# A gated cross-attention and expert kernel: weighted sums issued in pairs in the steps with projections

## The chip, the cores and the metric

The kernel runs on one core of a Trainium2 chip. The metric is device time in microseconds (us) of one execution. The median of 3 runs of the kernel before is 1040.38 us (1039.39 to 1043.51).

## The reference, cut to what matters

The input x is 32 batches of 100 rows of 256 numbers, the context 32 batches of 361 rows of 256. First there is cross-attention with 16 heads of 16 numbers each, then a feed-forward part with a shared MLP and 16 experts, of which each row takes two. The change touches only the attention:

```python
Qn = layernorm(Q, g_pre, b_pre); Kn = layernorm(K, g_pre, b_pre)
q = (Qn @ Wq.T).reshape(B, LQ, H, DH_Q)
k = (Kn @ Wk.T).reshape(B, LK, H, DH_Q)
v = (V @ Wv.T).reshape(B, LK, H, DH_V)
L = jnp.clip(jnp.einsum('bqhd,bkhd->bhqk', q, k) / TEMP, -10000.0, 10000.0)
A = softmax(L, axis=-1)
O = jnp.einsum('bhqk,bkhd->bqhd', A, v).reshape(B, LQ, DIM_O)
O = layernorm(O, g_ln, b_ln)
O = O + gelu(O @ Wo.T)
x = x + tanh(g_xattn[0]) * O
```

## The kernel before, in words

The function `attention` works on one batch per step, as a pipeline over batches. In step t of TensorE's program (line 1120) four batches are in work:

- batch t+3: its normalised x and context are transposed (zT, nT0, nT1: lines 971 and 979) and projected to q, k and v (Q, K0, K1: line 987; V0, V1, V2: line 998). q and k then go out to memory and come back stacked by DMAs of SyncE (SP), three steps ahead of their use.
- batch t+1: sixteen score products, one a head, for the row maxima only (M0 to M15, `scores_for_max`, line 1014). They alternate between two PSUM banks. VectorE reduces each bank to a maximum (`maximum`, line 689). Product h waits until the maximum of product h-2 is taken. `transpose_max` (mT0, mT1: line 1078) brings the negated maxima of eight heads into row form, ScalarE copies them and GpSimd (POOL) writes them into the stacked q.
- batch t: six score units (S0 to S5, `score_unit`, line 1024), each 8 heads by a third of the keys. There is one pair of PSUM banks for them, so unit u waits until ScalarE has taken the exponential of unit u-1 (`exps`, line 842). The exponentials (`probs`) have two buffers; exponential u waits for weighted sum u-2. The weighted sums (W0 to W5, `weighted`, line 1057) multiply a unit's exponentials with v. Each has 8 products, two records each, and its outputs are 32 partitions high at offsets 0, 32, 64 and 96, so four column tiles of TensorE are used in turn. All other products use 100 or more columns. W5 completes the batch.
- batch t-1: VectorE copies the sums out of PSUM (`take_sums`, line 695), TensorE transposes them (OT, `transpose_o`, line 1084), VectorE divides, ScalarE and POOL apply the layernorm, TensorE transposes the result (oT, line 1092), ScalarE copies it (`take_o_ln`, line 894) and TensorE projects it (OP, `project_o`, line 1100), which waits for that copy.

Every engine has one queue, written out by hand, and executes it in order. Transposes and projections share a ring of three PSUM banks (`PER`, line 300, `NR`, line 302), used in a fixed order; an item waits until the item three places ahead of it has been taken out. OT so waits for zT, which VectorE takes with `affine_x` (qnT, line 645).

TensorE's order in a step that has all four batches is: M0 zT nT0 S0 M1 nT1 OT M2 mT1 W0 M3 Q S1 M4 K0 M5 W1 M6 S2 K1 M7 W2 S3 M8 V0 M9 V1 M10 mT0 W3 S4 M11 V2 oT M12 W4 S5 M13 OP M14 W5 M15.

VectorE's order (line 735) at the start of a step is: copy of the sums, qnT (two halves), maximum 0, minus_max and its spread, maximum 1, division, maxima 2 and 3, the statistics of O and of the next context, maximum 4 and so on. ScalarE's order (line 912) at the end of a step is: exponential 3, v of V0, normalisation of the next batch, the copy of mT0, exponential 4, the copies of V1 and V2 (`take_values`, line 869), o_lnT, exponential 5, the copy of OP.

Steps -3 to -1 have projections and no scores of batch t, steps 0 to 28 have both, steps 29 to 32 have no projections; step 31 has an order of its own (`last_scores`, line 1108).

Of the kernel before, what the change touches and what calls it, by code (L numbers as in the profile page):

```python
# [11 lines left out]
B, LQ, LK, D = 32, 100, 361, 256  # L12
H, DH = 16, 16
KH = D // 128
# [279 lines left out]
def attention(nc, ins, m):  # L294
# [10 lines left out]
    with ExitStack() as ctx:  # L305
# [13 lines left out]
        norm = pair("ctx_over_std", [128, KT, D])  # L319
# [102 lines left out]
        def has(b):  # L422
            return 0 <= b < B
# [21 lines left out]
        with nc.Block() as block:  # L445
# [519 lines left out]
            def _(pe):  # L965
# [5 lines left out]
                def transpose_x(b):  # L971
                    pe.wait_ge(norm_done, b + 1)
                    free_bank("zT", b)
                    for k in range(KH):
                        last = nc.tensor.transpose(bank_of("zT", b)[:, k * LQ:(k + 1) * LQ],
                                                   zq[b % 2][:, k * 128:(k + 1) * 128], m.ident[0:LQ, 0:LQ])
                    last.then_inc(filled_by("zT", b), 1)

                def transpose_ctx(name, b, src, k):
                    free_bank(name, b)  # L980
                    for t in range(KT):
                        last = nc.tensor.transpose(bank_of(name, b)[:, KOFF[t]:KOFF[t] + KN[t]],
                                                   src[0:KN[t], t, k * 128:(k + 1) * 128],
                                                   m.ident[0:KN[t], 0:KN[t]])
                    last.then_inc(filled_by(name, b), 1)
# [28 lines left out]
                def scores_for_max(b, h, clips):  # L1014
                    if h == 0:
                        pe.wait_ge(qt_loaded[b % 4], copies(b // 4 + 1))
                        pe.wait_ge(kt_loaded[b % 4], copies(b // 4 + 1))
                    if 8 * b + h // 2:
                        pe.wait_ge(max_emptied[h % 2], 8 * b + h // 2)
                    k, g, i = h // HH, h % HH // 2, h % 2  # L1020
                    nc.tensor.matmul(mring[i][0:LQ, 0:LK], qt[b % 4][ALL, 2 * g + k, i, :], kt[b % 4][ALL, 2 * g + k, :],  # L1021
                                     start=True, stop=True).then_inc(max_filled[i], 1)

                def score_unit(b, u, clips):


                    k, t = u // KT, u % KT
                    w = b % 4
                    if t == 0:
                        pe.wait_ge(mrow_done, 2 * b + k + 1)  # L1030
                    if b == B - 1 and u == 1:
                        for i in range(2):
                            pe.wait_ge(max_emptied[i], 8 * B)
                    elif b == B - 1 and u > 1:
                        pe.wait_ge(exp_done, 6 * b + u - 1)
                    elif 6 * b + u:
                        pe.wait_ge(exp_done, 6 * b + u)
                    keys = slice(KOFF[t], KOFF[t] + KN[t])

                    def product(g, rows, start, stop):  # L1040
                        bank = score_banks(b, u)[0:KN[t], g // 2, g % 2 * 2 * LQ:(g % 2 + 1) * 2 * LQ]
                        return nc.tensor.matmul(bank, kt[w][rows, 2 * g + k, keys], qt[w][rows, 2 * g + k, :, :],  # L1042
                                                start=start, stop=stop, skip_group_check=clips)

                    if not clips:
                        for g in range(4):
                            last = product(g, slice(0, 128), True, True)
                    else:
                        for g in range(4):
                            last = product(g, ALL, g % 2 == 0, True)  # L1050
                        last.then_inc(raw_done, 1)
                        pe.wait_ge(clipped, 6 * b + u + 1)
                        for g in range(4):
                            last = product(g, MAX, False, True)
                    last.then_inc(scores_done, 1)
# [28 lines left out]
                def transpose_o(b):  # L1084
                    pe.wait_ge(sums_taken, b + 1)
                    free_bank("OT", b)
                    for g in range(HG):
                        last = nc.tensor.transpose(bank_of("OT", b)[0:LQ, 128 * g:128 * g + 128], sums[:, g, :],
                                                   m.ident[:, :])
                    last.then_inc(filled_by("OT", b), 1)  # L1090
# [17 lines left out]
                def last_scores(t, clips):  # L1108
# [8 lines left out]
                        weighted(t, u)  # L1117
                    project_o(t - 1)

                def step(t, clips):  # L1120
                    p, x, s, o = has(t + 3), has(t + 1), has(t), has(t - 1)
                    if t == B - 1:
                        last_scores(t, clips)
                        return
                    if x:
                        scores_for_max(t + 1, 0, clips)
                    if p:
                        transpose_x(t + 3)
                        transpose_ctx("nT0", t + 3, norm[(t + 3) % 2], 0)
                    if s:  # L1130
                        score_unit(t, 0, clips)
                    if x:
                        scores_for_max(t + 1, 1, clips)
                    if p:
                        transpose_ctx("nT1", t + 3, norm[(t + 3) % 2], 1)
                    if o:
                        transpose_o(t - 1)
                    if x:
                        scores_for_max(t + 1, 2, clips)
                    if s:  # L1140
                        transpose_max(t, 1)
                    if s:
                        weighted(t, 0)
                    if x:
                        scores_for_max(t + 1, 3, clips)
                    if p:
                        project("Q", t + 3, m.wq, qnT, range(KH), LQ, ["zT"])
                    if s:
                        score_unit(t, 1, clips)
                    if x:  # L1150
                        scores_for_max(t + 1, 4, clips)
                    if p:
                        project("K0", t + 3, m.wkc, cT, [0], LK, ["nT0", "nT1"])
                    if x:
                        scores_for_max(t + 1, 5, clips)
                    if s:
                        weighted(t, 1)
                    if x:
                        scores_for_max(t + 1, 6, clips)
                    if s:  # L1160
                        score_unit(t, 2, clips)
                    if p:
                        project("K1", t + 3, m.wkc, cT, [1], LK, [])
                    if x:
                        scores_for_max(t + 1, 7, clips)
                    if s:
                        weighted(t, 2)
                        score_unit(t, 3, clips)
                    if x:
                        scores_for_max(t + 1, 8, clips)  # L1170
                    if p:
                        project_v(t + 3, 0)
                    if x:
                        scores_for_max(t + 1, 9, clips)
                    if p:
                        project_v(t + 3, 1)
                    if x:
                        scores_for_max(t + 1, 10, clips)
                        transpose_max(t + 1, 0)
                    if s:  # L1180
                        weighted(t, 3)
                        score_unit(t, 4, clips)
                    if x:
                        scores_for_max(t + 1, 11, clips)
                    if p:
                        project_v(t + 3, 2)
                    if o:
                        transpose_o_ln(t - 1)
                    if x:
                        scores_for_max(t + 1, 12, clips)  # L1190
                    if s:
                        weighted(t, 4)
                        score_unit(t, 5, clips)
                    if x:
                        scores_for_max(t + 1, 13, clips)
                    if o:
                        project_o(t - 1)
                    if x:
                        scores_for_max(t + 1, 14, clips)
                    if s:  # L1200
                        weighted(t, 5)
                    if x:
                        scores_for_max(t + 1, 15, clips)
# [789 lines left out]
```

## Time and profile before

| what | value |
|---|---|
| median of 3 runs | 1040.38 us |
| the profiled execution's own time | 1041.86 us |
| span of its instructions | 1039.8 us |
| TensorE (PE) busy | 963.4 us, 93% |
| VectorE (DVE) busy | 649.9 us, 63% |
| GpSimd (POOL) busy | 568.6 us, 55% |
| ScalarE (ACT) busy | 506.3 us, 49% |
| mean granted TensorE clock | 0.972 |

PE is TensorE's matmul, PEld its weight load. The attention fills about 23 to 605 us of the span, the steps 0 to 28 about 60 to 563 us. In the timeline every row is one instruction or a run of equal ones: start, length, engine, line, what is written and read, the count, and in brackets the engine's idle time just ahead of it and what released it. The ends of TensorE's products are modelled, so distances between starts are the safer reading. A row with x2 gives the start of the first and the time to the end of the second.

### The profile page before, as it was taken

The numbers are of one execution on the slowest core, as the hardware profiler recorded it, in microseconds if no ns is written. First come the engines' busy times: TensorE is split into PE (matmuls) and PEld (weight loads), VectorE is DVE, ScalarE is ACT, GpSimd is POOL, SyncE is SP. The second block draws the span as 40 slices with busy tenths as digits, with TensorE's granted clock in tenths as the row PEclk, the third lists the DMA queues.
The fourth block names the chain that finished last, engine by engine and source line by source line (L and its number), as shares of the span: only waits on it lengthen the run. The fifth ranks groups of instructions, "written<-read, shape, count | busy, mean of one in ns | idle before, by whom it ended". The sixth has DMA issues, their size and how long they took to land. (4 is left out here: it accounts for less than half of the span.)

```text
span 1039.8 us, 21251 instructions
## 1 busy us (share of the span) xinstructions
PE 963.4 (93%) x7512; PEld 653.1 (63%) x7512; DVE 649.9 (63%) x1958; ACT 506.3 (49%) x934; POOL 568.6 (55%) x871
## 2 busy tenths in 40 slices
PE   5889999999999999999999838999889999999993
PEld 2557777777777777777776526666556566566552
DVE  4777777878787878787877656898513323323321
ACT  0556767676767676767675437676211211211210
POOL 0445656565756565656564442565704655655654
PEclk9999999999999999999999877999999999999996
DMA  6445443444344434444444002221124455665522
GB/s 201 131 123 135 118 128 108 130 124 125 108 127 120 131 107 125 125 126 117 115 121 132 18 24 79 65 80 37 49 94 96 90 129 111 119 146 122 113 52 21
DMA packets 109533, 109.75 MB, mean 106 GB/s; under 512 B 41192, under 2 KB 96384, under 8 KB 109434
## 3 DMA queue, kind: packets, MB, share of 16 engines
q1 hardware_dynamic: 77280, 99.79, 34.8%
q0 software_dynamic: 30720, 7.92, 5.5%
q8 instruction: 58, 0.95, 0.4%
q10 hardware_dynamic: 1434, 0.75, 0.3%
q14 instruction: 41, 0.34, 0.1%
HBM read 70.60 MB, written 44.71 MB: 111 GB/s over the span
## 5 line engine op out<-in xcount | busy, mean ns | idle before, releaser
L692 DVE TENSOR_REDUCE score_max<-max_ring 100x1 f32<-100x361 f32 x512 | 265.7, 526 | 116.1 <-PE max_ring L1021 115.7
L545 POOL TENSOR_TENSOR q_stacked<-minus_max_T,quarter_rows_bf 32x800 bf16<-32x800 bf16 x64 | 97.1, 1518 | 185.3 <-ACT minus_max_T L885 185.3
L847 ACT ACTIVATE probs<-scores 121x800 f32<-121x800 f32 x189 | 158.0, 836 | 37.3 <-PE scores L1042 35.4
L1021 PE MATMUL max_ring<-k_stacked,q_stacked 96*100 96x361 bf16 x512 | 166.2, 330 | 5.5 <-DVE score_max L692 4.9
L1724 POOL DMA_INDIRECT out<-y,output_row x64 | 126.7, 1980 | 26.1 <-issue 26.1
L1815 ACT ACTIVATE expert_silu<-gate_psum 128x500 f32<-128x500 f32 (+1 forms) x48 | 28.1, 586 | 202.0 <-PE up_psum L1762 170.3
L1072 PE MATMUL sum_bank<-probs,v 120*32 120x100 f32 (+1 forms) x3072 | 106.4, 256 | 5.6 <-ACT probs L847 5.2
L1042 PE MATMUL scores<-q_stacked,k_stacked 128*121 128x200 bf16 x756 | 101.6, 257 | 0.0
L1072 PEld LDWEIGHTS sum_bank<-probs,v 120*32 120x32 f32 (+1 forms) x3072 | 63.6, 109 | 58.6 <-ACT probs L847 36.2
L1008 PE MATMUL ring<-wv,ctx_over_std_T 128*120 128x256 f32 (+1 forms) x384 | 97.7, 378 | 0.0
L1702 POOL TENSOR_TENSOR expert_carrier<-eps 1x1 f32<-1x1 f32 x94 | 34.7, 468 | 107.8 <-DVE y L1835 46.2
L1783 PE MATMUL down_psum<-expert_down,hidden 128*125 128x256 f32 (+1 forms) x384 | 88.5, 387 | 3.1 <-issue 3.1
L1762 PE MATMUL gate_psum<-rows_T,expert_gate 128*128 128x500 f32 x192 | 90.0, 591 | 0.8 <-ACT rows_T L1807 0.8
L993 PE MATMUL ring<-ctx_over_std_T,key_weight_centered 128*128 128x361 f32 x256 | 89.7, 474 | 0.0
L1021 PEld LDWEIGHTS max_ring<-k_stacked,q_stacked 96*100 96x100 bf16 x512 | 63.5, 124 | 39.5 <-issue 19.3
L1783 PEld LDWEIGHTS down_psum<-expert_down,hidden 128*125 128x125 f32 (+1 forms) x384 | 73.6, 192 | 21.7 <-issue 5.4
L1042 PEld LDWEIGHTS scores<-q_stacked,k_stacked 128*121 128x121 bf16 x756 | 73.8, 135 | 15.3 <-issue 14.7
L1008 PEld LDWEIGHTS ring<-wv,ctx_over_std_T 128*120 128x120 f32 (+1 forms) x384 | 67.8, 183 | 9.9
L1846 DVE TENSOR_TENSOR hidden<-expert_silu,up_psum 128x500 f32<-128x500 f32 x32 | 21.6, 675 | 76.4 <-ACT expert_silu L1815 76.4
L1762 PE MATMUL up_psum<-rows_T,expert_up 128*128 128x500 f32 x128 | 58.9, 582 | 0.0
L1835 DVE TENSOR_TENSOR y<-down_psum,row_weight 125x512 f32<-125x512 f32 x32 | 22.1, 691 | 54.0 <-PE down_psum L1783 54.0
L993 PEld LDWEIGHTS ring<-ctx_over_std_T,key_weight_centered 128*128 128x128 f32 x256 | 45.8, 193 | 15.4 <-issue 0.5
(213 smaller groups left out, 1777.5 us busy)
## 6 DMA issues: line engine op xcount, KB each, us to landing
k_stacked<-k_rows SPq DMA_DIRECT2D x96, 180.5 KB, 3.4
k_rows<-k_hi_and_lo SPq DMA_DIRECT2D x32, 361.0 KB, 3.1
ctx_raw<-in_ctx SPq DMA_DIRECT2D x32, 360.0 KB
q_stacked<-q_of_pairs_rows SPq DMA_DIRECT2D x96, 100.0 KB, 2.8
expert_rows_weighted<-zeros SPq DMA_DIRECT2D x16, 503.9 KB
rows<-expert_rows_weighted SPq DMA_DIRECT2D x16, 503.9 KB
q_of_pairs_rows<-q_of_pairs SPq DMA_DIRECT2D x32, 200.0 KB, 1.9
expert_gate<-in_w_gate SPq DMA_DIRECT2D x16, 352.0 KB, 5.7
```

What stands on the lines that cost most here:

```text
L545: nc.gpsimd.tensor_tensor(qt[b % 4][MAX, slots(k), :, :], mT[MAX, :].unsqueeze(1).to_broadcast([32, HH, LQ]) .rearrange("p (g i) q -> p g ...
L692: nc.vector.reduce_max(mx[b % 2][:, h:h + 1], mring[h % 2][0:LQ, 0:LK], axis=X).then_inc(max_emptied[h % 2], 1)
L847: nc.scalar.activation(probs[u % 2][0:KN[u % KT], :, :].rearrange("p (c h) q -> p c (h q)", c=2), score_banks(b, u)[0:KN[u % KT], :, 0:4 * ...
L993: last = nc.tensor.matmul(bank_of(name, b)[:, i * n:(i + 1) * n], w[:, k, mt * 128:(mt + 1) * 128], src[:, k, :], start=k == 0, stop=k == ...
L1008: last = nc.tensor.matmul(bank_of(name, b)[0:KN[t], at:at + D], cT[:, k, KOFF[t]:KOFF[t] + KN[t]], m.wv[:, k, :], start=k == 0, stop=k == ...
L1021: nc.tensor.matmul(mring[i][0:LQ, 0:LK], qt[b % 4][ALL, 2 * g + k, i, :], kt[b % 4][ALL, 2 * g + k, :], start=True, stop=True).then_inc(ma ...
L1042: return nc.tensor.matmul(bank, kt[w][rows, 2 * g + k, keys], qt[w][rows, 2 * g + k, :, :], start=start, stop=stop, skip_group_check=clips)
L1072: last = nc.tensor.matmul(ob[32 * g:32 * g + 32, group * LQ:(group + 1) * LQ], v[b % 4][0:KN[t], t, 4 * group + g, :], probs[u % 2][0:KN[t ...
L1702: nc.gpsimd.tensor_tensor(carrier[:, i:i + 1], m.eps[0:1, 0:1], m.eps[0:1, 0:1], ALU.add)
L1724: nc.gpsimd.indirect_dma_start(out=out_rows, out_offset=bass.IndirectOffsetOnAxis(ap=at_f[s][:, t:t + 1], axis=0), in_=y[s][:, t, :], in_o ...
L1762: last = nc.tensor.matmul(bank[:, 0:CAP], wt[:, k, 128 * f:128 * f + 128], xT[s][:, k, :], start=k == 0, stop=k == KH - 1)
L1783: last = nc.tensor.matmul(dn[i][0:RN, j, :], hid[s][0:FN[f], f, t * RN:(t + 1) * RN], w[s][2][0:FN[f], f, :], start=f == 0, stop=f == NF - 1)
```

## The change

TensorE's program gets a second step function, used wherever batch t+3 and batch t both exist (steps 0 to 28). It issues the same instructions in another order: M0 zT nT0 S0 M1 nT1 OT M2 mT1 M3 Q S1 M4 K0 M5 W0 W1 M6 S2 K1 M7 S3 M8 V0 M9 V1 M10 mT0 W2 W3 S4 M11 V2 oT M12 S5 M13 OP M14 W4 W5 M15. No other engine's program changes, nor any wait.

```diff
+                def dense_step(t, clips):
+                    scores_for_max(t + 1, 0, clips)
+                    transpose_x(t + 3)
+                    transpose_ctx("nT0", t + 3, norm[(t + 3) % 2], 0)
+                    score_unit(t, 0, clips)
+                    scores_for_max(t + 1, 1, clips)
+                    transpose_ctx("nT1", t + 3, norm[(t + 3) % 2], 1)
+                    if has(t - 1):
+                        transpose_o(t - 1)
+                    scores_for_max(t + 1, 2, clips)
+                    transpose_max(t, 1)
+                    scores_for_max(t + 1, 3, clips)
+                    project("Q", t + 3, m.wq, qnT, range(KH), LQ, ["zT"])
+                    score_unit(t, 1, clips)
+                    scores_for_max(t + 1, 4, clips)
+                    project("K0", t + 3, m.wkc, cT, [0], LK, ["nT0", "nT1"])
+                    scores_for_max(t + 1, 5, clips)
+                    weighted(t, 0)
+                    weighted(t, 1)
+                    scores_for_max(t + 1, 6, clips)
+                    score_unit(t, 2, clips)
+                    project("K1", t + 3, m.wkc, cT, [1], LK, [])
+                    scores_for_max(t + 1, 7, clips)
+                    score_unit(t, 3, clips)
+                    scores_for_max(t + 1, 8, clips)
+                    project_v(t + 3, 0)
+                    scores_for_max(t + 1, 9, clips)
+                    project_v(t + 3, 1)
+                    scores_for_max(t + 1, 10, clips)
+                    transpose_max(t + 1, 0)
+                    weighted(t, 2)
+                    weighted(t, 3)
+                    score_unit(t, 4, clips)
+                    scores_for_max(t + 1, 11, clips)
+                    project_v(t + 3, 2)
+                    if has(t - 1):
+                        transpose_o_ln(t - 1)
+                    scores_for_max(t + 1, 12, clips)
+                    score_unit(t, 5, clips)
+                    scores_for_max(t + 1, 13, clips)
+                    if has(t - 1):
+                        project_o(t - 1)
+                    scores_for_max(t + 1, 14, clips)
+                    weighted(t, 4)
+                    weighted(t, 5)
+                    scores_for_max(t + 1, 15, clips)
+
                 def step(t, clips):
                     p, x, s, o = has(t + 3), has(t + 1), has(t), has(t - 1)
+                    if p and s:
+                        dense_step(t, clips)
+                        return
```

## Rows read from the trace of the kernel before

**Rows 1.** The page, busy time, share of the span and instructions of TensorE.
```profile
PE 963.4 (93%) x7512; PEld 653.1 (63%) x7512; DVE 649.9 (63%) x1958; ACT 506.3 (49%) x934; POOL 568.6 (55%) x871
```

**Rows 2.** Windows of step 0 and steps 1 to 27: length, busy by engine, clock, DMA.
```profile
60.40:83.20 22.80, 18.79 (x188) 13.69 (x188) 15.87 (x40) 11.79 (x22) 6.59 (x10) 0.93 0.46 119
83.20:307.10 223.90, 221.22 (x2393) 161.76 (x2394) 175.74 (x521) 153.29 (x300) 139.52 (x234) 1.00 0.44 121
307.10:548.00 240.90, 238.13 (x2576) 174.13 (x2576) 189.26 (x561) 165.13 (x323) 150.27 (x252) 1.00 0.44 120
```

**Rows 3.** Timeline of TensorE: OT in steps 1, 28 and 29.
```profile
83.21 0.62 PE L1088 MATMUL ring<-ident,sums 128*100 128x128 f32 x4 [0.32 <-DVE qnT L649]
...
548.04 0.61 PE L1088 MATMUL ring<-ident,sums 128*100 128x128 f32 x4 [0.20 <-DVE qnT L649]
...
564.58 0.64 PE L1088 MATMUL ring<-ident,sums 128*100 128x128 f32 x4
```

**Rows 4.** Timeline of TensorE in one step: M15 M0, OT, mT1, W0, M3, Q; V2, M13, OP, M14, W5, M15 M0.
```profile
408.22 0.63 PE L1021 MATMUL max_ring<-k_stacked,q_stacked 96*100 96x361 bf16 x2
...
410.36 0.61 PE L1088 MATMUL ring<-ident,sums 128*100 128x128 f32 x4 [0.20 <-DVE qnT L649]
...
410.99 0.30 PE L1081 MATMUL ring<-ident,minus_max_spread 100*128 100x100 f32 x1
411.22 0.55 PE L1072 MATMUL sum_bank<-probs,v 121*32 121x100 f32 x16
411.70 0.36 PE L1021 MATMUL max_ring<-k_stacked,q_stacked 96*100 96x361 bf16 x1
411.89 1.03 PE L993 MATMUL ring<-qnT,wq 128*128 128x100 f32 x8
...
421.52 1.03 PE L1008 MATMUL ring<-wv,ctx_over_std_T 128*120 128x256 f32 x4
...
423.67 0.32 PE L1021 MATMUL max_ring<-k_stacked,q_stacked 96*100 96x361 bf16 x1
423.83 1.03 PE L1104 MATMUL ring<-wo,o_lnT 128*100 128x256 f32 x4
424.70 0.32 PE L1021 MATMUL max_ring<-k_stacked,q_stacked 96*100 96x361 bf16 x1
424.95 0.55 PE L1072 MATMUL sum_bank<-probs,v 120*32 120x100 f32 x16
425.43 0.63 PE L1021 MATMUL max_ring<-k_stacked,q_stacked 96*100 96x361 bf16 x2
```

**Rows 5.** Timeline of VectorE: maxima 14 and 15, copied sums, qnT, maximum 1.
```profile
407.85 0.53 DVE L692 TENSOR_REDUCE score_max<-max_ring 100x1 f32<-100x361 f32 x1 [0.49 <-PE max_ring L1021]
408.61 0.53 DVE L692 TENSOR_REDUCE score_max<-max_ring 100x1 f32<-100x361 f32 x1 [0.24 <-PE max_ring L1021]
409.06 0.56 DVE L697 COPY sums<-sum_bank 128x400 f32<-128x400 f32 x1
409.55 0.66 DVE L649 TENSOR_SCALAR qnT<-ring,gain_offset_pre 128x100 f32<-128x100 f32 x2
...
410.84 0.52 DVE L692 TENSOR_REDUCE score_max<-max_ring 100x1 f32<-100x361 f32 x1
```

**Rows 6.** Timeline of ScalarE: exponential 4, v, o_lnT and the copy of OP.
```profile
421.90 0.84 ACT L847 ACTIVATE probs<-scores 120x800 f32<-120x800 f32 x1
422.64 0.83 ACT L875 ACTIVATE v<-ring,std 120x256 f32<-120x256 f32 x2
423.35 0.35 ACT L824 ACTIVATE o_lnT<-ring 128x200 f32<-128x200 f32 x1
...
424.90 0.39 ACT L824 ACTIVATE o_projection<-ring 100x256 f32<-100x256 f32 x1 [0.19 <-PE ring L1104]
```

**Rows 7.** Timeline of TensorE in step 0: M2 and W5.
```profile
64.88 0.36 PE L1021 MATMUL max_ring<-k_stacked,q_stacked 96*100 96x361 bf16 x1 [2.99 <-DVE score_max L692]
...
80.60 0.55 PE L1072 MATMUL sum_bank<-probs,v 120*32 120x100 f32 x16 [0.62 <-ACT probs L847]
```

## Prediction

> **What bounds the kernel now.** I first read the page's busy shares: TensorE is busy for 93% of the span [rows 1], so moves in its queue look as if they must pay directly. The windows say where the change acts and at what clock: from 83 to 548 us TensorE's granted clock is 1.00, the upper level of 2.4 GHz, and only in step 0 (60 to 83 us) is it 0.93 [rows 2]. Third, the timeline, one instruction per step: the transposes of the sums (OT, line 1088) start at 83.21 in step 1, at 548.04 in step 28 and at 564.58 in step 29 [rows 3]. The first two are 27 periods apart: (548.04 - 83.21) / 27 = 17.22 us, with no step that stands out. So one step, read closely, stands for all.
>
> In what follows M0 to M15 are the sixteen score products for the maxima, S0 to S5 the score units and W0 to W5 the weighted sums (16 records each). In TensorE's timeline of one step [rows 4] I look at distances between starts, since ends are modelled. Two places show that TensorE does not set the pace alone. OT starts with 0.20 us of idle put down to VectorE's qnT [rows 3, 4]. M15 starts at 408.22, its maximum at 408.61, then VectorE's copy of the sums at 409.06 and the two qnT halves at 409.55, which end at 410.21; OT follows at 410.36 [rows 4, 5]. **M15 to OT is 2.14 us and every link of it is VectorE's in its program order.** The second: o_lnT (ScalarE) ends at 423.35 + 0.35 = 423.70, and the output projection (OP) that needs it starts at 423.83 [rows 4, 6]. M13 starts 0.16 ahead of OP, the normal distance, so this wait costs nothing yet, but it has no slack: W4, issued between M12 and S5, is what fills the time.
>
> **What it removes: three entries and three exits.** M14 to W5 is 0.25 where M13 to OP is 0.16: entering a weighted sum costs 0.09. W0 to M3 is 0.48, the sum itself; M3 to Q is 0.19 instead of 0.16: leaving it costs 0.03, and about 0.01 more ahead of a score unit [rows 4]. I take 0.13 for entry and exit together. Six sums in six places become three pairs, which saves 3 x 0.13 = 0.39 us a step if TensorE is never made to wait and the join within a pair costs nothing. No pair stands in the trace. The bounds of a join are 0.13 (as dear as leaving and entering again) and, below nothing, -0.03 (the exit part of the 0.48 that I may have counted into the sum). I take 0: the nearest rows are the 16 products inside a sum, which run at 0.48 / 16 = 0.03 us each with the same column tiles. Over three pairs and 28 steps the ends are -2.5 and +10.9 us.
>
> The Trainium skill, TensorEngine Tiling (Array Packing), section Key Properties, says that changing the tiling mode drains TensorE, while different tiles of a mode run side by side. The entry of 0.09 in the rows agrees; by that rule alone the change pays its 0.39 a step, and this is the first rival below.
>
> **What it moves, part one: M3 loses its cover.** M3 may only start when VectorE has reduced M1's bank (same buffer parity). That maximum starts at 410.84 and ends at 411.36 [rows 5], behind the qnT halves and maximum 0, so it keeps its distance from OT. W0 stood between mT1 (410.99) and M3 (411.70) and covered it. Without W0, TensorE would be ready at 410.99 + 0.23 - 0.09 = 411.13 [rows 4]. How long after its maximum can a product start? Maximum 14 ends at 407.85 + 0.53 = 408.38 and M0, the second of the pair at 408.22, starts at 408.22 + 0.63 - 0.32 = 408.53: 0.15 [rows 4, 5]. So M3 starts at 411.51: **a new stall of 0.38 us**. W0's work is not lost, it is done later beside W1. That later place delays S2 and the exponential 2, but S3 is now ahead of W2, so exponential 3 is sooner; I find no third stall up to V2. V2 then starts at 421.52 - 0.26 (two joins) + 0.38 = 421.64, which is 0.12 late against OT.
>
> **Part two: OP loses its cover.** TensorE's own way from V2 to OP is 423.83 - 421.52 = 2.31 with W4 in it, and 2.31 - 0.48 - 0.13 = 1.70 without. ScalarE's way is this: V2 ends at 421.64 + 1.03 = 422.67; ScalarE takes a result 0.04 after its modelled end (OP 423.83 + 1.03, its copy at 424.90 [rows 4, 6]), so v is copied at 422.71; that ScalarE is free by then I take from its order: what stands ahead (exponential 4, at 421.90 now) hangs on V0, mT0 and S4, none of which comes more than the same 0.12 later, and V0 sooner, so 422.76 would be the worst. From that copy to OP it takes 423.83 - 422.64 = 1.19 [rows 4, 6], whatever TensorE does: OP at 423.90, where TensorE alone would be there at 421.64 + 1.70 = 423.34. **A second new stall, 0.56 us.**
>
> **Part three: M15 is pushed back.** W4's 0.48 now lies between OP and M15. That is already in the count (the work of W4 is neither added nor removed), but it decides what can't be caught up: M15 gates the VectorE leg of 2.14 us, so the time lost ahead of it goes whole into the period. TensorE's M0, transposes, S0 and M1 still lie inside that leg, as now. M0's small wait for maximum 14 (0.15) is gone, but only inside the same leg, so it is worth nothing.
>
> **Nothing else.** No DMA, no ScalarE, VectorE or GpSimd instruction is added, removed or moved, and the ring of three banks is filled in the same order. SP and POOL queues see their inputs (q, k, minus_max_T) shifted by some 0.1 to 0.3 us inside a step of 17; k and q are wanted three steps later. W0 waits for the copied sums later than now, hence more loosely.
>
> **The sum.** Per step -0.39 + 0.38 + 0.56 = +0.55 us: a period of 17.77. From the OT of step 1 to that of step 29 there are 28 such legs: +15.4 us. Step 0 has no OP; there W5 waited 0.62 us for exponential 5 [rows 7], and S5 comes sooner without W4 ahead of it. TensorE gains at most that wait; I take -0.4. Total +15.0. Against the profiled execution, 1041.9 us (span 1039.8 and about 2 around it), that is 1056.9; the median of the three runs shown is 1.5 lower, so I forecast 1055.4. What this kernel's measurement can tell from no change is about 0.5%, 5 us.
>
> **The rivals.** *A, faster: the switches were the price and TensorE is the bound.* If ScalarE and VectorE run ahead more than I think, neither M3 nor OP stalls and the step loses 0.39: -10.9 - 0.4, so 1029. For it: 93% busy, and entries that cost 0.09 each. Against it: it needs o_lnT some 0.6 us sooner, with the copies of v between it and V2. Chance 0.10.
>
> *B, no change: only M3 stalls.* Were o_lnT ready by 423.2, the step would move by -0.39 + 0.38 = -0.01: 1040. For it: exponential 4 and the other ScalarE work come sooner. Against it: V2's own end, which nothing brings forward. Chance 0.09.
>
> *C, slower still: a join costs a switch.* Then the pair W0, W1 and the pair W2, W3 delay V2, and W4, W5 delay M15, by 0.13 each: 1055.4 + 10.9 = 1066. It decides if the 17th product of a pair starts over 0.1 us late. For it: the second sum reads other probabilities and another v tile. Against it: the 16 products inside a sum change weights every time at 0.03. Chance 0.06.
>
> *D, slower: the clock falls.* Stalls of 0.38 and 0.56 a step come on top of the 0.20 at OT. In step 0, one of whose pauses lasts 2.99 us [rows 7], the granted clock was 0.93 [rows 2]; 7% of the 17.0 us that TensorE is busy in a step (221.22 of 223.90 us for 13 steps [rows 2]) would be 1.2 a step, 33 in all: 1088. As none of the new pauses is near that one, chance 0.02. The Trainium skill, TensorE: Matmul & The Clock Gate, section A second HAM failure mode, tells of a kernel in which short idles between groups of products made the clock swing; the rows at 1.00 here, with such idles in every step, do not show it.
>
> **How the numbers follow.** My forecast has 0.73. Its own terms move it: M3 0.05 sooner or later (1.4 us), o_lnT 0.1 either way (2.8), a partly paid join (up to 5). That makes 1050 to 1062; to hold 8 in 10 with rivals left out I widen it to 1046 to 1063. Slower by over 0.5%: 0.73 + 0.06 + 0.02, less 0.01 for an outcome of mine under 1045.6, gives 0.80. Same: 0.09 + 0.01 = 0.10. Faster: 0.10.
>
> **What would show it.** In the changed kernel the period from OT to OT is 17.7 to 17.8 (A: 16.8, B: 17.2, C: 18.2). mT1 to M3 is 0.52, with TensorE's idle ahead of M3 put down to VectorE's score_max. V2 to OP is 2.26, with idle ahead of OP put down to o_lnT. OP to M15 is 0.87 + 0.25 + 0.48 + 0.48 = 2.08 against 1.60, and M15 to OT stays 2.14. A pair takes 0.96 from its first product to the next instruction. I am wrong if OP follows M13 by 0.16, or if M15 to OT shrinks: then VectorE was not the fixed leg that I read.

## The result and the profile after

The changed kernel takes 1046.37 us (median of 9 runs, 1045.12 to 1053.22) against 1040.38 us (9 runs, 1038.1 to 1044.66). The ratio is 1.0062, 95% interval 1.004 to 1.0085: slower, by some 6 us, where 15 were forecast. Its profiled execution took 1047.69 us with a span of 1045.6, 5.8 over the span before.

The transposes of the sums (OT), one a step, show where the time lies. This is TensorE's timeline of the changed kernel in steps 1, 28 and 29, to be read against [rows 3]:

```profile
84.62 0.61 PE L1088 MATMUL ring<-ident,sums 128*100 128x128 f32 x4 [0.32 <-DVE qnT L649]
...
556.75 0.62 PE L1088 MATMUL ring<-ident,sums 128*100 128x128 f32 x4 [0.33 <-DVE qnT L649]
573.37 0.65 PE L1088 MATMUL ring<-ident,sums 128*100 128x128 f32 x4
```

From step 1 to step 28 it is now 472.13 us, before 464.83: +7.3 over 27 periods. A period is 17.50 us (two of them are 17.29), and was 17.21 (one of them, from 152 us on, was 17.35, so it is not quite as the prediction has it, that no step stands out). Step 0 was 0.8 shorter. The rest is not the change's: step 0 began 2.2 us later (M0 at 62.46 against 60.26), and from the OT of step 29 to the end it is 472.2 us against 475.2. Over all traces of this study, whose code is the same there, that last stretch was 470.7 to 477.9 us long. So I compare orders by their period, which repeats to 0.01 or 0.02 us but for a few odd steps in some traces, and use the times as a check.

One step of TensorE's timeline in the changed kernel, to be read against [rows 4]: V2, M13, OP, M14, the pair W4 W5, M15 with M0, and then OT, mT1 and M3 of the next step:

```profile
410.60 1.03 PE L1008 MATMUL ring<-wv,ctx_over_std_T 128*120 128x256 f32 x4
...
412.14 0.32 PE L1021 MATMUL max_ring<-k_stacked,q_stacked 96*100 96x361 bf16 x1
412.79 1.11 PE L1104 MATMUL ring<-wo,o_lnT 128*100 128x256 f32 x4 [0.32 <-ACT o_lnT L824]
413.73 0.32 PE L1021 MATMUL max_ring<-k_stacked,q_stacked 96*100 96x361 bf16 x1
413.98 0.89 PE L1072 MATMUL sum_bank<-probs,v 120*32 120x100 f32 x32
414.80 0.51 PE L1021 MATMUL max_ring<-k_stacked,q_stacked 96*100 96x361 bf16 x2
...
416.94 0.62 PE L1088 MATMUL ring<-ident,sums 128*100 128x128 f32 x4 [0.33 <-DVE qnT L649]
...
417.57 0.30 PE L1081 MATMUL ring<-ident,minus_max_spread 100*128 100x100 f32 x1
418.01 0.36 PE L1021 MATMUL max_ring<-k_stacked,q_stacked 96*100 96x361 bf16 x1
```

In the same step, ScalarE's o_lnT ahead of OP and VectorE's maximum 1 ahead of M3:

```profile
412.40 0.34 ACT L824 ACTIVATE o_lnT<-ring 128x200 f32<-128x200 f32 x1
```
```profile
417.43 0.53 DVE L692 TENSOR_REDUCE score_max<-max_ring 100x1 f32<-100x361 f32 x1
```

OP now stands with 0.32 us of idle put down to ScalarE's o_lnT, in every step. M13 (412.14) to OP (412.79) is 0.65 instead of 0.16, though V2 to OP fell from 2.31 to 2.19. OP to M15 is 2.01 (1.60 before), of which the pair takes 0.82. M15 to OT is 2.14, as before. mT1 to M3 is 0.44, and a free TensorE needs 0.14. The profile records no idle ahead of M3; that it waits for maximum 1 is read from that maximum's end, 417.43 + 0.53 = 417.96, 0.05 ahead of M3.

There is one stall that I had not counted. TensorE and, below it, VectorE and GpSimd some us further on in the changed kernel:

```profile
425.32 1.03 PE L1008 MATMUL ring<-wv,ctx_over_std_T 128*120 128x256 f32 x4
426.18 0.32 PE L1021 MATMUL max_ring<-k_stacked,q_stacked 96*100 96x361 bf16 x1
426.52 0.28 PE L1081 MATMUL ring<-ident,minus_max_spread 100*128 100x100 f32 x1
```
```profile
425.16 0.73 DVE L686 TENSOR_SCALAR minus_max_spread<-minus_max 100x8 f32<-100x8 f32 x1
425.80 0.58 DVE L666 SCALAR_TENSOR_TENSOR k_hi_and_lo<-ring,key_offset,k_hi_and_lo 128x361 bf16<-128x361 f32 x1
```
```profile
425.13 0.73 POOL L571 TENSOR_TENSOR o_gained<-o_norm,gain_ln 100x256 f32<-100x256 f32 x1
```

M10 to mT0 is 0.34 instead of 0.16. mT0 takes over the ring bank that VectorE empties with k_lo for K1; that ends at 425.80 + 0.58 = 426.38, so TensorE waits. One reason that k_lo is late is the little spread of the maxima ahead of it, which lasts 0.73 us: it starts 0.03 us into GpSimd's 0.73 us multiplication and ends 0.03 behind it. The kernel before had this overlap too, but smaller. There the spread started 0.36 us into the multiplication and lasted 0.40:

```profile
418.92 0.40 DVE L686 TENSOR_SCALAR minus_max_spread<-minus_max 100x8 f32<-100x8 f32 x1
```
```profile
418.56 0.73 POOL L571 TENSOR_TENSOR o_gained<-o_norm,gain_ln 100x256 f32<-100x256 f32 x1
```

The other reason is that TensorE reaches V1 sooner: the spread started 0.37 ahead of V1 (418.92, V1 at 419.29) and now starts 0.16 ahead (425.16, V1 at 425.32). The step from 255.48 to 272.76 (the OP starts) is one of the two short ones; there the spread was ahead of GpSimd and took 0.17, and M10 to mT0 was 0.16 again:

```profile
267.85 0.17 DVE L686 TENSOR_SCALAR minus_max_spread<-minus_max 100x8 f32<-100x8 f32 x1
267.94 0.58 DVE L666 SCALAR_TENSOR_TENSOR k_hi_and_lo<-ring,key_offset,k_hi_and_lo 128x361 bf16<-128x361 f32 x1
```
```profile
268.05 0.73 POOL L571 TENSOR_TENSOR o_gained<-o_norm,gain_ln 100x256 f32<-100x256 f32 x1
```
```profile
268.87 0.32 PE L1021 MATMUL max_ring<-k_stacked,q_stacked 96*100 96x361 bf16 x1
269.03 0.25 PE L1081 MATMUL ring<-ident,minus_max_spread 100*128 100x100 f32 x1
```

With the same order and no such wait this step is 0.21 us shorter, so the third stall is worth 0.21 a step: 0.18 ahead of mT0 and 0.03 behind it.

The granted clock is not part of it; from 83 to 553 us it is 1.00 as before. The windows of the changed kernel:

```profile
83.00:307.00 224.00, 213.94 (x2352) 161.96 (x2350) 174.86 (x518) 150.67 (x295) 138.10 (x233) 1.00 0.43 120
307.00:553.00 246.00, 234.46 (x2583) 177.13 (x2582) 191.19 (x562) 165.43 (x326) 150.79 (x254) 1.00 0.43 118
```

TensorE is busy for 213.94 of 224.00 us, 95.5%, where it was 98.8% [rows 2]: less work in a longer time.

### The profile page after: what moved, and what is told of

The parts are those of the page before. It is cut to its first block and busy times, and to the rows that moved or that the text cites. A ratio compares the mean times of both kernels' runs of the same rounds, so it can differ in the third digit from the quotient of the medians.

```text
span 1045.6 us, 21251 instructions
## 1 busy us (share of the span) xinstructions
PE 952.4 (91%) x7512; PEld 658.7 (63%) x7512; DVE 651.6 (62%) x1958; ACT 504.1 (48%) x934; POOL 567.6 (54%) x871
## 5 line engine op out<-in xcount | busy, mean ns | idle before, releaser
L692 DVE TENSOR_REDUCE score_max<-max_ring 100x1 f32<-100x361 f32 x512 | 262.6, 525 | 122.5 <-PE max_ring L1021 121.9
L1021 PE MATMUL max_ring<-k_stacked,q_stacked 96*100 96x361 bf16 x512 | 163.5, 330 | 10.3 <-DVE score_max L692 5.8
L1042 PE MATMUL scores<-q_stacked,k_stacked 128*121 128x200 bf16 x756 | 99.1, 254 | 0.0
L1072 PE MATMUL sum_bank<-probs,v 120*32 120x100 f32 (+1 forms) x3072 | 88.7, 254 | 4.8 <-ACT probs L847 4.5
L1833 PE MATMUL down_psum<-expert_down,hidden 128*125 128x256 f32 (+1 forms) x384 | 85.8, 379 | 3.1 <-issue 3.1
L1042 PEld LDWEIGHTS scores<-q_stacked,k_stacked 128*121 128x121 bf16 x756 | 78.9, 135 | 13.1 <-issue 11.1
```

Of the source, the lines that this page charges most:

```text
L692: nc.vector.reduce_max(mx[b % 2][:, h:h + 1], mring[h % 2][0:LQ, 0:LK], axis=X).then_inc(max_emptied[h % 2], 1)
L1072: last = nc.tensor.matmul(ob[32 * g:32 * g + 32, group * LQ:(group + 1) * LQ], v[b % 4][0:KN[t], t, 4 * group + g, :], probs[u % 2][0:KN[t ...
L1833: last = nc.tensor.matmul(dn[i][0:RN, j, :], hid[s][0:FN[f], f, t * RN:(t + 1) * RN], w[s][2][0:FN[f], f, :], start=f == 0, stop=f == NF - 1)
```

## The experiments

Theory T: TensorE saves time in every pair, and pays for each cover that the pair takes away (M3 behind maximum 1, OP behind o_lnT, mT0 behind k_lo), and for what is put ahead of M15. Rival P: TensorE's work alone sets the time. Other rivals stand with the kernel that tests them. All edits are in `dense_step`, starting from the order of the kernel before.

**pair1_only**

```diff
-  mT1 W0 M3 ... M5 W1 M6
+  mT1 M3 ... M5 W0 W1 M6
```


> Only W0 is moved, to stand ahead of W1; all else as in the kernel before. Theory T (a pair saves 0.25 us of TensorE, and what it uncovers is paid): M3 waits for maximum 1, mT1 to M3 is 0.44 with idle put down to score_max, against 0.14 if TensorE were free; the pair takes 0.83 to the next instruction. Period from OT to OT: 17.22 - 0.25 + 0.30 = 17.27, time within 2 us of before. Rival P (TensorE is the bound, the joins alone decide): 16.97, 7 us faster.

Measured: period 17.27; 1043.84 us, ratio to before 1.0013 (0.9987 to 1.004). mT1 to M3, in TensorE's timeline of this kernel, is 0.44, though no idle is recorded ahead of M3:

```profile
416.38 0.30 PE L1081 MATMUL ring<-ident,minus_max_spread 100*128 100x100 f32 x1
416.82 0.36 PE L1021 MATMUL max_ring<-k_stacked,q_stacked 96*100 96x361 bf16 x1
...
419.85 0.90 PE L1072 MATMUL sum_bank<-probs,v 121*32 121x100 f32 x32
420.67 0.36 PE L1021 MATMUL max_ring<-k_stacked,q_stacked 96*100 96x361 bf16 x1
```

The pair takes 0.82, and W0's cover was worth more than the join. P's 16.97 is ruled out.

**pair2_only**

```diff
-  M7 W2 S3 ... mT0 W3 S4
+  M7 S3 ... mT0 W2 W3 S4
```


> Only W2 is moved, to stand ahead of W3. Theory T: the pair saves 0.25, but mT0 comes sooner and waits for k_low (its ring bank), by 0.1 to 0.2 us: period 17.05 to 17.17, 1 to 5 us faster than before. If the wait of mT0 needs the shift of M3 too, it is 16.97 (7 us faster). Rival P: 16.97.

Measured: period 16.94; 1030.95 us, ratio 0.9904 (0.9873 to 0.9934); the period accounts for 7.6 of the 12 us, the rest lies within the interval. There is no stall at mT0 (M10 at 412.74, mT0 at 412.89), so my first range missed and the last sentence held. The whole saving of the pair arrives, 0.27 us a step: nothing stood behind W2's cover. P foretold 16.97 as well, so this run does not tell it from T.

**pair3_only**

```diff
-  M12 W4 S5 M13 OP M14 W5 M15
+  M12 S5 M13 OP M14 W4 W5 M15
```


> Only W4 is moved, to stand ahead of W5, behind OP. Theory T: V2 to OP is 2.19 instead of 2.31, with idle put down to o_lnT; OP to M15 is 2.01 instead of 1.60; M15 to OT stays 2.14. Period 17.22 - 0.12 + 0.41 = 17.51, 8 us slower than before: this pair alone is the whole loss. Rival P: 16.97, 7 us faster.

Measured: period 17.56; 1049.66 us, ratio 1.0078 (1.0052 to 1.0104). TensorE's timeline of this kernel has it all:

```profile
427.29 1.03 PE L1008 MATMUL ring<-wv,ctx_over_std_T 128*120 128x256 f32 x4
...
429.53 1.11 PE L1104 MATMUL ring<-wo,o_lnT 128*100 128x256 f32 x4 [0.25 <-ACT o_lnT L824]
430.47 0.32 PE L1021 MATMUL max_ring<-k_stacked,q_stacked 96*100 96x361 bf16 x1
430.72 0.89 PE L1072 MATMUL sum_bank<-probs,v 120*32 120x100 f32 x32
431.54 0.51 PE L1021 MATMUL max_ring<-k_stacked,q_stacked 96*100 96x361 bf16 x2
...
433.68 0.62 PE L1088 MATMUL ring<-ident,sums 128*100 128x128 f32 x4 [0.33 <-DVE qnT L649]
```

V2 to OP is 2.24 (0.05 over what I expected), OP to M15 2.01, M15 to OT 2.14. This pair alone costs 0.35 a step, more than the whole change.

**w4_late_unpaired**

```diff
-  M12 W4 S5 M13 OP M14 W5 M15
+  M12 S5 M13 OP W4 M14 W5 M15
```


> W4 stands between OP and M14, W5 where it was, so no pair at all; TensorE's work is that of before. Theory T (W4 has left the time in which ScalarE makes o_lnT and lies in the leg from OP to M15): V2 to OP 2.19, OP to M15 is 1.60 + 0.60 + 0.07 = 2.27; period 17.22 - 0.12 + 0.67 = 17.77, 15 us slower. Rival J (it is something about pairs, their shared accumulation or their buffers, that costs): no change from before, 17.2.

Measured: period 17.82; 1059.09 us, ratio 1.016 (1.0117 to 1.0202). OP, W4, M15 and OT in TensorE's timeline of this kernel:

```profile
416.00 1.11 PE L1104 MATMUL ring<-wo,o_lnT 128*100 128x256 f32 x4 [0.25 <-ACT o_lnT L824]
417.04 0.55 PE L1072 MATMUL sum_bank<-probs,v 120*32 120x100 f32 x16
...
418.28 0.63 PE L1021 MATMUL max_ring<-k_stacked,q_stacked 96*100 96x361 bf16 x2
...
420.42 0.61 PE L1088 MATMUL ring<-ident,sums 128*100 128x128 f32 x4 [0.20 <-DVE qnT L649]
```

OP to M15 is 2.28 and M15 to OT 2.14. Without any pair, with TensorE's work unchanged, the late W4 costs 0.61 a step. Rival J is out, and so is P.

**pairs_1_and_2**

```diff
 (against the changed kernel)
-  M12 S5 M13 OP M14 W4 W5 M15
+  M12 W4 S5 M13 OP M14 W5 M15
```


> The changed kernel with W4 put back between M12 and S5: pairs W0 W1 and W2 W3 stay. Theory T: OP no longer waits for o_lnT. If the steps' parts add, the period is 17.22 + 0.05 (pair 1 alone) - 0.28 (pair 2 alone) = 16.99. But in the changed kernel V1 to mT0 was 1.20 us instead of 1.02, with mT0 behind k_low on VectorE; pair 2 alone did not show that. If this wait comes from both pairs together, the period is 16.99 + 0.18 = 17.17. The difference between 16.99 and 17.17 tells whether the third stall belongs to the two pairs or to the late W4.

Measured: period 17.21 (two of 17.00); 1040.87 us, ratio 0.9987 (0.9959 to 1.0015). The third stall is there without the late W4, and takes what the two pairs together would have gained (0.21). TensorE, VectorE and GpSimd in this kernel:

```profile
421.36 0.32 PE L1021 MATMUL max_ring<-k_stacked,q_stacked 96*100 96x361 bf16 x1
421.70 0.28 PE L1081 MATMUL ring<-ident,minus_max_spread 100*128 100x100 f32 x1
```
```profile
420.33 0.72 DVE L686 TENSOR_SCALAR minus_max_spread<-minus_max 100x8 f32<-100x8 f32 x1
```
```profile
420.30 0.72 POOL L571 TENSOR_TENSOR o_gained<-o_norm,gain_ln 100x256 f32<-100x256 f32 x1
```

**m15_first**

```diff
-  OP M14 W5 M15
+  OP M14 M15 W5
```


> Only M15 is moved, ahead of W5; no pair. Theory T (VectorE's leg from M15 to OT sets the end of every step): period 17.22 - 0.25 = 16.97, 7 us faster. Rival P (TensorE's work sets it): 17.22, no change, as TensorE's work is the same.

Measured: period 16.88; 1030.99 us, ratio 0.991 (0.9875 to 0.9946). VectorE's timeline of this kernel has maxima 14 and 15 back to back (x2), where [rows 5] have a gap:

```profile
418.43 0.97 DVE L692 TENSOR_REDUCE score_max<-max_ring 100x1 f32<-100x361 f32 x2 [0.49 <-PE max_ring L1021]
419.32 0.56 DVE L697 COPY sums<-sum_bank 128x400 f32<-128x400 f32 x1
419.81 0.66 DVE L649 TENSOR_SCALAR qnT<-ring,gain_offset_pre 128x100 f32<-128x100 f32 x2
```

TensorE's work is the same and the step is 0.33 shorter: the leg through VectorE does set the end of a step. I had put it at 0.25, as the gap alone, but the two maxima now start 0.44 apart (0.97 - 0.53) where they started 0.76 apart (408.61 - 407.85 in [rows 5]), which is 0.32.

**changed_m15_first**

```diff
 (against the changed kernel)
-  M14 W4 W5 M15
+  M14 M15 W4 W5
```


> The changed kernel with M15 issued ahead of W4 and W5 instead of behind them; TensorE's work and all pairs as in the changed kernel. Theory T (what the late W4 costs is that it holds back M15 and with it VectorE's leg): maximum 15 follows maximum 14 at once, the sums are copied when W5 ends, about 2.47 us after OP instead of 2.86. Period 17.50 - 0.39 = 17.11, under that of the kernel before although OP still waits for o_lnT. Rival O (the stall at OP is all of the loss): 17.50.

Measured: period 16.96; 1032.02 us, ratio 0.9893 (0.9859 to 0.9927). OP still waits 0.33 us for o_lnT in this kernel, and yet the order with all three pairs is now faster than before. The gain, 0.54, is larger than the 0.39 that I worked out; 0.48 of it lies between OP and OT (416.21 to 419.88, 3.67 us, against 2.01 + 2.14 = 4.15), the rest between OT and M3 (1.01 against 1.07). Rival O is out.

**pairs_12_34**

```diff
-  mT1 W0 M3 ... M5 W1 M6 ... M7 W2 S3 ... mT0 W3 S4 ... M12 W4 S5
+  mT1 W0 M3 ... M5 M6 ... M7 W1 W2 S3 ... mT0 S4 ... M12 W3 W4 S5
```


> Other pairs: W1 beside W2 (behind M7) and W3 beside W4 (behind M12), W0 and W5 where they were, so that M3 and OP keep their covers. Two joins save 0.50 of TensorE's time. Theory T: V0 comes 0.25 sooner, but W4 then waits for exponential 4 and OP for o_lnT, which ScalarE gives a fixed 5.5 us after V0: period 16.95 to 17.0. Rival P: 17.22 - 0.50 = 16.72.

Measured: period 16.94; 1031.4 us, ratio 0.9911 (0.9882 to 0.994). Two joins that keep both covers give no more than one. As T said, W4 waits for exponential 4 (shown below), but OP does not stall: it follows M13 by 0.15.

**pair2_m15_first and pairs_12_34_m15_first**

The edits of pair2_only and of pairs_12_34, each with that of m15_first.

> Pair 2 alone, and M15 issued ahead of W5 instead of behind it. Theory T: the leg from OP to OT is set by VectorE, which stands idle between maxima 14 and 15 by 0.24 us now; with M15 first it goes from one to the other, then copies the sums when W5 is done. Period 16.94 - 0.25 = 16.69, time about 14 us less than before's from pair 2 and M15 together. Rival: TensorE reaches OT no sooner (M0's wait for maximum 14 and the ring), period 16.94.

> Pairs W1 W2 and W3 W4, and M15 ahead of W5. Theory T: what M15 first gave elsewhere (0.33 a step, from 17.22 to 16.88 and from 16.94 to 16.61) comes off 16.94 here too: 16.61 or a little less, time near 1022. If TensorE's own work, 0.25 less than with one pair, now set the end, it would be 16.4.

Measured: periods 16.61 and 16.61; 1022.01 us, ratio 0.9822 (0.9795 to 0.9848), and 1022.53 us, ratio 0.9833 (0.9804 to 0.9861). In the first, OT starts without recorded idle. The second has one join more and the same period, so another chain than TensorE's work bounds it. Its trace shows which: ScalarE's exponential 4. TensorE's weight loads of the pair W3 W4, and that exponential:

```profile
409.52 0.33 PEld L1072 LDWEIGHTS sum_bank<-probs,v 121*32 121x32 f32 x16 [0.21 <-issue]
410.14 0.33 PEld L1072 LDWEIGHTS sum_bank<-probs,v 120*32 120x32 f32 x16 [0.29 <-ACT probs L847]
```
```profile
409.25 0.84 ACT L847 ACTIVATE probs<-scores 120x800 f32<-120x800 f32 x1
```

W4's loads start 0.05 after the exponential ends (409.25 + 0.84 = 410.09). The pair W3 W4 so takes 1.10 to S5 where W1 W2 in the same kernel takes 0.83: the 0.27 lost there is the gain of one join. ScalarE runs without a gap from its copy of V0's v (406.67) to that exponential, so it is not S4 that it waits for. pairs_12_34 has the same wait (0.28). The order with pair 2 and M15 first beats the kernel before by 1.8% and the changed one by some 24 us.

## Why the prediction was right and wrong

The direction and most of the mechanism held: two covers went, both stalls stand in the trace where they were foretold, and VectorE's leg kept its 2.14 us. **The step that failed is the price of the join**, and beside it a third stall was put at nothing. I put entry and exit together at 0.13 and the join at 0, with -0.03 as its lowest bound. Measured, a lone sum holds TensorE for 0.48 to the next instruction and a pair for 0.82 or 0.83: the second sum adds 0.35, so the join is worth another 0.13. With the entry (0.09) and the outer exit (0.03 or 0.04) a pair saves 0.25 to 0.27, not 0.13; pair2_only gained 0.27 by itself. So the first term of the sum, -0.39 for three pairs, should have been -0.75 or a little more. The exit was hidden in the 0.48, and the trace of before had it. Its weight loads around W1 are:

```profile
414.73 0.33 PEld L1072 LDWEIGHTS sum_bank<-probs,v 120*32 120x32 f32 x16 [0.42 <-issue]
415.21 0.12 PEld L1021 LDWEIGHTS max_ring<-k_stacked,q_stacked 96*100 96x100 bf16 x1 [0.15 <-issue]
```

Sixteen loads take 0.33, then the loads stand still for 0.15 us before those of the next product, which has another shape. In the pair of the changed kernel 32 loads run without a gap, with the 0.15 once at the end:

```profile
421.03 0.67 PEld L1072 LDWEIGHTS sum_bank<-probs,v 121*32 121x32 f32 x32 [0.42 <-issue]
421.86 0.12 PEld L1021 LDWEIGHTS max_ring<-k_stacked,q_stacked 96*100 96x100 bf16 x1 [0.15 <-issue]
```

Dividing 0.48 by 16 spread this pause over the products and made the join look free of gain. The Trainium skill, TensorEngine Tiling (Array Packing), section Key Properties, has a change of tiling mode drain TensorE; I had let the entry stand for it, and the rows agree with a pause at either side.

The sum by its terms, foretold and measured, in us a step:

| term | foretold | measured |
|---|---|---|
| three pairs | -0.39 | -0.75 to -0.81 |
| M3 behind maximum 1 | +0.38 | +0.30 |
| OP behind o_lnT | +0.56 | +0.49 |
| OP to M14 after a wait | 0 | +0.07 |
| mT0 behind k_lo | 0 | +0.21 |
| period | +0.55 | +0.29 |

The measured terms give +0.26 to +0.32. The OP row is 2.19, less 2.31 - 0.48 - 0.13 = 1.70.

- *M3.* The stall came, smaller. M3 starts 0.05 after maximum 1 (417.43 + 0.53 = 417.96, M3 at 418.01), not 0.15. What else is in M0's 0.15 is not shown.
- *OP.* V2 to OP is 2.19 where I had 2.26, mostly by the same latency. After the wait OP's weight loads start with it (412.78, OP at 412.79) and not 0.08 ahead of it (423.75 and 423.83 before), and OP to M14 is 0.94 instead of 0.87.
- *No third stall.* Wrong: mT0 waits. The prediction found no stall up to V2, but did not weigh VectorE's spread beside GpSimd's multiplication. pairs_1_and_2 shows that it takes both pairs: alone, pair 1 costs 0.06 and pair 2 gains 0.27, together they are 0.00 instead of -0.21. The spread lasted 0.40 us before, 0.32 with pair 1, 0.16 with pair 2 and 0.72 or 0.73 with both.
- *M15.* Right. w4_late_unpaired and m15_first show it from both sides.
- *Number of steps.* 28 legs, the last without the mT0 stall (+0.08). Step 0 gained 0.8 where I took 0.4.
- *Rivals.* A fell in pair1_only, pair3_only and w4_late_unpaired. B fell as OP did stall. C had the sign of the join wrong. D did not occur.

The range began at 1046.0 us and the median came out just inside it, but the forecast moved 15 us where 6 came, and a range built on a join between -0.03 and +0.13 a pair left out the side on which it fell. That the median came inside is partly luck: the join was priced 0.36 a step too high, 10 us over 28 steps, and the third stall, which was not foretold, gave back some 6 of them.

## What to carry to other kernels

Before instructions are put together to save a switch, ask of each that moves what it was hiding: in a queue that runs in order, a filler between a producer and its consumer is not idle baggage, and the pair that needs no cover (here W2 with W3) gives the gain alone. To price a switch, look at the gaps between weight loads on both sides of a group; dividing the group's length by its count buries them. And where a leg through another engine closes the loop of a step, the instruction that opens the leg (here M15) goes first: that was worth more than any pair.

## What the runs showed of the hardware that was not expected

The spread, a VectorE instruction on 100 x 8 elements, took 0.15 to 0.19 us wherever it did not start inside GpSimd's multiplication on 100 x 256 (line 571, 0.72 or 0.73 us). In the twelve traces 261 of the spreads did start inside it, at many different points. Each of them ended 0.01 to 0.04 us after that multiplication, and so lasted anything from 0.26 to 0.73 us.

The Trainium skill, SBUF — State Buffer, section SBUF: two separate sides, has a port pair that GpSimd shares with VectorE instructions in a two-port mode or with two inputs in SBUF, and that whichever starts first holds for its whole instruction, the other blocked. The rows agree for the VectorE instruction, as does the 0.17 ahead of GpSimd's 268.05. That the spread ran in such a mode is in no row. From the other side nothing is seen: where the multiplication started up to 0.1 us inside a spread, it still lasted 0.72 or 0.73. That this lock is the cause was not tried by itself.
